# A last wait moved from GpSimd to the sync engine, and register loads moved behind the gating product

### What is the reference?

```python
# conditioned linear layer
base = einsum('btd,od->bto', x, W)
logits = einsum('btd,ed->bte', x, Wr) + one_hot(language) * 5.0
gates = top-2 softmax of logits, spread over 8 adapters
y = base + 2.0 * einsum('bter,bte,eor->bto', einsum('btd,erd->bter', x, A), gates, B)
# feed-forward layer, E = 16, TOPK = 4, inner width 256
scores = sigmoid(y @ gate_w.T) + bias
topk_w, topk_idx = top_k(scores, 4);  topk_w = topk_w / sum(topk_w)
z = silu(einsum('th,eih->eti', y, Wg)) * einsum('th,eih->eti', y, Wu)
out = einsum('eti,ehi->th', z * cw, Wd)          # cw: the weights by expert
out = x + out + silu(y @ Sg.T) * (y @ Su.T) @ Sd.T
```

### What does the change do?

The sync engine's last wait was for a semaphore that GpSimd raised after its own wait for the last landings. Now the sync engine loads the two counts, works out the number of blocks and waits for the four landing semaphores itself. On VectorE the two register loads for the next block, which stood ahead of `product`, stand behind it; on ScalarE the one load, which stood ahead of `gate` (the silu), stands behind it.

```diff
-        all_added = sem("all_added")
...
             sp.wait_ge(out_begun, 2 * 16)
-            sp.wait_ge(all_added, 1)
+            groups = sp.value_load(group_count[0:1, 0:1], min_val=1, max_val=GROUPS)
+            half = sp.value_load(half_count[0:1, 0:1], min_val=0, max_val=1)
+            blocks = groups * UNROLL + half * HALF_GROUP + HEAD
+            for buf in range(OUTS):
+                sp.wait_ge(rows_landed[buf], ((blocks + (OUTS - 1 - buf)) // OUTS + SHARED_TURNS) * 16)
+            sp.sem_inc(sp_tick, 1)
...
                 high_x(b + 1, 1 - par)
+                gate(TILES + b, par)
                 entries = beginning, act.value_load(split_at(b + 1), min_val=0, max_val=E)
                 if carry:
                     for reg, value in zip(carried, entries):
                         act.reg_mov(reg, value)
-                gate(TILES + b, par)
...
                 low_x(b + 1, 1 - par)
+                product(b, u, expert)
                 following = (beginning, dve.value_load(split_at(b + 1), min_val=0, max_val=E),
                              dve.value_load(expert_at(b + 1), min_val=0, max_val=E - 1))
                 if carry:
                     for reg, value in zip(carried, following):
                         dve.reg_mov(reg, value)
-                product(b, u, expert)
...
-            for buf in range(OUTS):
-                landed(end + half * HALF_GROUP, buf)
-            pool.sem_inc(all_added, 1)
```

### What does the profiler show before the change?

How to read it: one execution, slowest core, us unless ns; L and a number is a source line. 1 busy time by engine, 2 the same in 40 slices (tenths; PEclk the granted TensorE clock), 3 DMA queues, 4 the chain that set the end, 5 groups by cost and what they waited for, 6 DMA issues and landing times.

```text
span 309.3 us, 6049 instructions
## 1 busy us (share of the span) xinstructions
PE 285.6 (92%) x1422; PEld 227.7 (74%) x1423; DVE 158.4 (51%) x320; ACT 144.6 (47%) x296; POOL 123.3 (40%) x106
## 2 busy tenths in 40 slices
PE   6999999999949999799999999989999999999940
PEld 3987887767838777687888888868878788787620
DVE  1883554888634578553733642683555433232310
ACT  3716533413533667644734734773556533433410
POOL 0000000011995326465565546455465556454430
PEclk9999999999975999999999999999999999999996
DMA  7984111002758998999998698588665765656342
GB/s 245 408 340 170 68 70 69 1 8 37 273 170 150 323 266 262 248 242 282 276 237 255 99 279 172 81 259 159 124 104 105 119 112 114 107 105 107 42 62 34
DMA packets 17494, 50.88 MB, mean 165 GB/s; under 512 B 3536, under 2 KB 3536, under 8 KB 17424
## 3 DMA queue, kind: packets, MB, share of 16 engines
q0 software_dynamic: 9744, 22.61, 39.6%
q1 hardware_dynamic: 7136, 25.81, 23.2%
q10 hardware_dynamic: 576, 2.10, 1.8%
HBM read 35.75 MB, written 16.85 MB: 170 GB/s over the span
## 4 chain that ended last, share of the span: by engine, by line
PE 67%; DMA 10%; DVE 6%; POOL 5%; issue 4%; ACT 3%; DVEq 1%; SPq 1%; ACTq 0%; POOLq 0%
PE bank L922 19%; PE bank L924 18%; PE bank L923 18%; DMA raw<-weights 7%; PE bank L1010 4%; POOL lane_hot L1177 4%; PE bank L915 3%; PE bank L987 2%; DMA xT<-x_t 2%; PE bank L948 1%; DMA xg<-y_rows,row_i 1%; PE bank L1064 1%; ACT w_hi L430 1%; DVE z_lo L788 1%; DVE w_lo L638 1%
## 5 line engine op out<-in xcount | busy, mean ns | idle before, releaser
L1203 POOL DMA_INDIRECT out_rows<-o_sb,row_i x34 | 55.2, 1625 | 37.6 <-issue 21.2
L922 PE MATMUL bank<-w_hi,x_hi 128*128 (+1 forms) x152 | 66.7, 439 | 0.2 <-issue 0.2
L924 PE MATMUL bank<-w_hi,x_lo 128*128 (+1 forms) x152 | 60.0, 395 | 0.0
L923 PE MATMUL bank<-w_lo,x_hi 128*128 (+1 forms) x152 | 59.6, 392 | 0.0
L1186 POOL DMA_INDIRECT xg<-y_rows,row_i x39 | 40.4, 1036 | 43.1 <-DVE acond L803 38.5
L638 DVE TENSOR_TENSOR w_lo<-raw,w_hi (+1 forms) x72 | 45.6, 688 | 13.4 <-ACT w_hi L430 12.6
L430 ACT CAST w_hi<-raw (+1 forms) x72 | 39.8, 621 | 10.1 <-SPq L360 7.9
L467 ACT COPY o_sb<-bank 128x512 f32<-128x512 f32 x46 | 26.9, 584 | 35.2 <-PE bank L924 35.2
L922 PE MATMUL bank<-w_hi,z_hi 128*128 (+1 forms) x92 | 37.9, 412 | 4.5 <-DVE z_lo L788 4.4
L793 DVE TENSOR_TENSOR x_lo<-bank,x_hi 128x512 fp32r<-128x512 f32 x39 | 26.9, 689 | 23.3 <-ACT x_hi L461 23.1
L788 DVE TENSOR_TENSOR z_lo<-bank,z_hi 128x256 fp32r<-128x256 f32 x46 | 19.4, 421 | 37.6 <-ACT z_hi L457 36.1
(11 more groups left out here) (157 smaller groups left out, 409.3 us busy)
## 6 DMA issues: line engine op xcount, KB each, us to landing
raw<-weights SPq DMA_DIRECT2D x24, 768.0 KB, 8.0
y_rows<-y_sb SPq DMA_DIRECT2D x8, 256.0 KB, 2.0
out_rows<-o_sb POOLq DMA_DIRECT2D x8, 256.0 KB, 6.1
xT<-x_t ACTq DMA_DIRECT2D x3, 512.0 KB, 7.8
xg<-y_rows,row_i POOLq DMA_INDIRECT x39, 4.0
out_rows<-o_sb,row_i POOLq DMA_INDIRECT x34, 5.1
xT<-x_t SPq DMA_DIRECT2D x1, 512.0 KB, 7.2
wcond<-cond_w SPq DMA_DIRECT2D x1, 512.0 KB, 9.3
```

The source lines that it names most:

```text
L922: mm(acc, hi(c), wh(c), start=(c == 0), stop=False)
L923: mm(acc, hi(c), wl(c), start=False, stop=False)
L924: last = mm(acc, lo(c), wh(c), start=False, stop=(c == of - 1))
L1203: pool.indirect_dma_start(out=out, out_offset=bass.IndirectOffsetOnAxis(ap=row_i[:, b:b + 1], axis=0), in_=o_sb[:, b % OUTS], in_offset=No ...
```

### How long did it take before?

| | |
|---|---|
| median of 3 runs | 309.54 us (307.43 to 312.43) |
| the profiled execution's own time | 311.1 us |
| its span in the trace | 309.3 us |
| TensorE matmul busy | 285.6 us, 92% |
| VectorE busy | 158.4 us, 51% |
| ScalarE busy | 144.6 us, 47% |
| GpSimd busy | 123.3 us, 40% |
| chain that ended last, by engine | PE 67%, DMA 10%, DVE 6%, POOL 5%, issue 4%, ACT 3% |

### What happened to the run time?

The kernel now needs 2.0% more time.

| | before | after |
|---|---|---|
| median | 309.5 us (6 runs) | 315.0 us (6 runs, 313.71 to 316.2) |
| ratio | 1 | 1.0204, 95% interval 1.0174 to 1.0235 |
| the profiled execution's own time | 311.1 us | 315.56 us |
| its span | 309.3 us | 313.8 us |

315.0 us lies outside the forecast range. The changed kernel is slower, clear of noise; whether by more than 2% the interval leaves open. All ratios in this text are taken from fast runs alone, which leaves out two of ten runs with the last wait alone moved (313.8 and 314.74 us) and two of ten with the loads behind the splitting (314.29 and 314.71 us), so a ratio differs a little from the quotient of the medians beside it.

What follows compares the result with a forecast made beforehand. The prediction took TensorE to set the pace through the expert blocks. A 0.7 us loss less 0.4 us of gains made 0.3 us more than 309.54, so 309.8 us, range 307.3 to 312.2.

Steps and rivals of the forecast that it cites:

- The loss from loads ahead of the splitting: Where weights are split late, moved loads stand before the splitting: 0.3 to 0.4 us each, perhaps two places, 0.7 us lost.
- TensorE as the pace-setter: Expert blocks: from 215 us the chain of waits runs through TensorE's products one after the other; the change removes nothing there.
- The last block: Gating product could start 1.02 us earlier; ScalarE's next rounding allows at most 0.36 us, the loads leave 0.2 us gain.
- The earlier product in other blocks: Blocks before the last: loads already run during VectorE's silu wait; only the rival counted gains from smaller waits for the product.
- The rival forecast: Splitting never late enough to matter; last block's whole 1.0 us, 0.2 us handover and smaller product waits gained: 307.9 us.
- The handover of the last wait: Kernel's end: sync engine's wait ends at 304.9 us, GpSimd's last register step at 304.7; removing the handover gains 0.2 us.
- the remaining 4.4 us: Kernel's end: the time left after the sync engine's last wait to the end of the span, claimed to stay.

### Why was the prediction wrong?

The prediction said 309.8 us, in a range of 307.3 to 312.2, as the sum of a small loss and two small gains. The measured time is 315.0 us against 309.5 us.

**The main cause.** VectorE's two register loads, which ran while VectorE waited for the silu, now stand behind the gating product and ahead of the splitting of the weights. In a splitting step the splitting begins 2.06 us after the product instead of 1.12 us, the low part of z follows it, and TensorE waits for that. With VectorE's loads alone moved the kernel took 315.16 us against 308.67 us, a ratio of 1.0207. With the loads of both engines put behind the splitting, and all else as in the changed kernel, it took 309.91 us, 1.0029. That moved ScalarE's load too, whose part was smaller.

**The loss from loads ahead of the splitting: right in its kind, mis-sized.** This was the step that failed. Where weights are split late, the prediction saw the moved loads in front of the splitting and counted 0.3 to 0.4 us at perhaps two places, 0.7 us. TensorE waited for the low part of z for 10.2 us in ten waits instead of 4.4 us in six, 5.8 us more, and the stretch from the first block's product to the last one's took 4.8 us longer. There were two errors. First the price: the 0.3 us of a single load was taken for the whole, where two loads with their register work held VectorE's queue from 239.03 to about 240.2 us in one step and delayed its splitting by 0.94 us (0.5 to 1.3 us in four such steps). Then the number of places: only waits that the trace of before already showed were counted. The steps in which the subtraction came just in time had no idle time in that trace, and the delay turned them into waits as well. Of the 5.8 us, 1.7 us is not splitting at all: the last group's wait grew from 0.64 to 1.43 us and the last block's from 0.24 to 1.16 us, with the loads standing ahead of the subtraction itself.

**TensorE as the pace-setter.** The prediction read a chain of TensorE products one after the other, from 215 us on, as the pace of the blocks, and looked for losses elsewhere. But after the change two new waits, 0.75 us at 227.8 us and 0.70 us at 243.46 us, fell into just that stretch. Such a chain tells what ended last, not how much later something else may come. In the trace of before, the subtraction of z at 237.85 us began right behind the splitting, with no idle time ahead of it, and ended at 238.27 us, 0.16 us ahead of TensorE's product at 238.43: TensorE lost nothing there, and next to no slack was left. The Trainium skill, Perfetto Trace Analysis, Optimization Strategy, advises to find the gaps on the engine that should be saturated and what blocks it there. By this rule the reading here is the gaps, 4.4 us against 10.2 us, and the trace agrees: TensorE's busy time differs by 1.0 us and says nothing.

**The last block.** A gain of 0.2 us was counted. The product did begin earlier, 0.15 us behind the silu instead of 1.02. But the loads and the register work behind them then held the queue until 301.56 us, the subtraction of z began 0.52 us after its input was ready, and TensorE waited 1.16 us instead of 0.59 and 0.24 us. The gain became a loss of 0.3 us. The estimate that the loads would be out of the way just in time was too low, for the first load took 0.63 us behind the product in the chain of waits there.

**The earlier product in other blocks.** The rival forecast, 307.9 us, leaned on it, and the prediction took the loads to be hidden behind the wait for the silu. They nearly were: in six steps between 218 and 246 us before, the product began 0.22 to 0.58 us after the silu's end, and in the changed kernel 0.15 us after it where VectorE was free. But TensorE hardly waited for the product: in the whole block stage before once, the 0.59 us of the last block. So an earlier product had nothing else to gain.

**ScalarE's load.** It was not priced apart; the same 0.7 us had to cover it. Moved alone, it made the kernel 0.88% slower, 2.7 us: the roundings of a split began 0.91 us after the silu instead of 0.38 us.

**The handover of the last wait.** It was counted as 0.2 us, the time from GpSimd's last register step to the sync engine's wait, and the remaining 4.4 us were taken as fixed. Moved alone, the wait made the kernel 0.38% faster, 1.2 us (0.4 to 1.9), and the time from the last copy to the end was 0.8 us shorter. Of those 4.4 us, 4.12 were GpSimd's closing drain. That began only when GpSimd's own wait was over, and it now overlaps with the landing.

**What stays open.** The spans of the two profiled executions differ by 4.5 us, the medians by 5.5 us, and on the chip of the experiments the ratio for VectorE's part stands for 6.4 us. The profiled execution of before took 1.6 us more than its median, and that of after 0.6 us, so a part of about 1 us is not to be seen in this pair of traces. A part of the spread between executions lies ahead of the first block, in how long TensorE's clock stays at the lower of its two levels, 1.2 GHz (a granted clock of 0.50) instead of 2.4 GHz: from 95 to 100 us the granted clock was 0.60 in the profile before, 0.52 after and 0.81 with the last wait alone moved. TensorE had been nearly idle just before, 0.48 us busy between 85 and 90 us before the change. No instruction of the change runs that early, and whether it bears on this stretch was not tried. In this pair of traces that stretch explains none of the loss: the first block's product began at 109.52 us before and at 109.22 us after. But with the last wait alone moved it began at 108.01 us, so half of the 3.0 us by which that profiled span is shorter is not the wait's.

### What carries over to other kernels?

Here register work cost TensorE almost nothing while VectorE's queue would wait for the silu, and behind that wait two loads with their register steps, 1.2 us, delayed the splitting by 0.5 to 1.3 us. Before moving it, look for what comes next in that queue in the busiest kind of step, and take the whole chain of loads and register operations, not one load. A wait that is zero in the trace is not slack: count the steps in which the last input arrives with no idle time ahead of it. Give the last wait for landings to an engine with nothing left to close, so that the others close down meanwhile; here that gained 0.8 to 0.9 us at the end.

### What did the runs show of the hardware?

GpSimd's closing drain took 4.12 us when it began after its additions had landed (before, and 4119 ns with either engine's loads alone moved), and 8.45 to 8.61 us when it began with an addition under way (the changed kernel, and those with the last wait alone moved and with the loads behind the splitting). In the changed kernel the drain ended 3.25 us after the sync engine's wait was over, so only about 0.9 us of the 4.12 were gained.

A register load from the table in SBUF took 306 ns on VectorE's queue in the median before, and the two loads with their register steps, read in one step after the change, 1.2 us. The Trainium skill, DMA: Bandwidth & Descriptors, Latency and other measured facts, gives a floor of about 600 ns for a tensor_load; the loads measured here, from a table in SBUF, are shorter, and the measurement decides. Right behind a running product the first of the two took 420 ns in the median.

At the end of the last group of blocks VectorE's chain of waits has a piece of 3.54 us before the change and 2.80 us after, between two register steps, in which the engine waited for nothing that the profile shows. It stands behind the loads in both, and its cause was not tried.
